# Attention scores and softmax of two tiles in every second slot of a post-norm transformer layer

### What is the reference?

```python
q = (src @ Wq + bq).reshape(B, nb, bs, H, dk)     # nb 32, bs 64, H 8, dk 128
k = (src @ Wk + bk).reshape(B, nb, bs, H, dk)
v = (src @ Wv + bv).reshape(B, nb, bs, H, dk)
scores = einsum('bnqhd,bnkhd->bhnqk', q, k) * dk ** (-0.5)
probs = softmax(scores, axis=-1)
out = einsum('bhnqk,bnkhd->bnqhd', probs, v).reshape(B, S, D)
attn = out @ Wo + bo
x = layernorm(x + attn)
x = layernorm(x + x @ sign(weight).T)
```

### What was edited?

`score_tiles(t)` gives the tiles whose scores slot t makes: t+2 and t+3 in an even slot, none in an odd one. TensorE, ScalarE, VectorE and the order of the banks follow it; on VectorE `softmax_in` of the second tile comes behind `softmax_sum` of the first, and `softmax_sum` and `softmax_out` of the second stand at the end of the slot. On ScalarE the Exp of the second tile stands behind `center(t)`.

```diff
@@ -28,7 +28,6 @@
 NST = 4
 NWF = 8
 V_AHEAD = 1
-S_AHEAD = 2
 F_BEHIND = 3
 Y_BEHIND = F_BEHIND + 1
 P_ON_PE = 4
@@ -50,6 +49,13 @@
     return ((n - 24) // 8) % 2, 2 + (n - 24) // 16, n % 8
 
 
+def score_tiles(t):
+
+    if t % 2:
+        return []
+    return [i for i in (t + 2, t + 3) if i < NT]
+
+
 def slot_chunks(t):
     lo, hi = QK_IN_SLOT.get(t, (0, 0))
     mid = min(lo + QK_FIRST, hi)
@@ -65,7 +71,7 @@
     u += [("Q1", i) for i in range(2, 8)]
     u += [("QK", n) for n in range(8, 18)] + [("S", 0)] + [("QK", n) for n in range(18, 21)] + [("S", 1)]
     u += [("QK", n) for n in range(21, 24)]
-    u += [("P", 0), ("V", 0), ("V", 1), ("P", 1), ("S", S_AHEAD)]
+    u += [("P", 0), ("V", 0), ("V", 1), ("P", 1)] + [("S", i) for i in score_tiles(0)]
     for t in range(NT):
         first, rest = slot_chunks(t)
         u += [("A", 2 * t), ("A", 2 * t + 1)]
@@ -74,8 +80,8 @@
         if 0 < t and t + 1 < P_ON_PE:
             u += [("P", t + 1)]
         u += [("QK", n) for n in first]
-        if 0 < t and t + S_AHEAD < NT:
-            u += [("S", t + S_AHEAD)]
+        if 0 < t:
+            u += [("S", i) for i in score_tiles(t)]
         u += [("O", 2 * t), ("O", 2 * t + 1)]
         if t >= F_BEHIND:
             u += [("F", 2 * (t - F_BEHIND)), ("F", 2 * (t - F_BEHIND) + 1)]
@@ -428,7 +434,8 @@
             p_transpose(0)
             v(0)
             p_transpose(1)
-            scores(S_AHEAD)
+            for i in score_tiles(0):
+                scores(i)
             for t in range(NT):
                 first, rest = slot_chunks(t)
                 attn_out(t)
@@ -438,8 +445,9 @@
                     p_transpose(t + 1)
                 for n in first:
                     qk(n)
-                if 0 < t and t + S_AHEAD < NT:
-                    scores(t + S_AHEAD)
+                if 0 < t:
+                    for i in score_tiles(t):
+                        scores(i)
                 out_proj(t)
                 if t >= F_BEHIND:
                     ffn(t - F_BEHIND)
@@ -577,7 +585,7 @@
                 first, rest = slot_chunks(t)
                 ao_evict(t)
                 if t == 0:
-                    exp(S_AHEAD)
+                    exp(2)
                 if 0 < t <= LATE_CENTER:
                     center(t - 1)
                 if t >= Y_BEHIND:
@@ -593,8 +601,8 @@
                     wf_sign(6)
                 for n in first:
                     qk_evict(n)
-                if 0 < t and t + S_AHEAD < NT:
-                    exp(t + S_AHEAD)
+                if 0 < t and score_tiles(t):
+                    exp(t + 2)
                 if t == 0:
                     wf_sign(2)
                     wf_sign(3)
@@ -604,6 +612,8 @@
                     wf_sign(7)
                 if t >= LATE_CENTER:
                     center(t)
+                if score_tiles(t):
+                    exp(t + 3)
                 for n in rest:
                     qk_evict(n)
             for t in range(NT - Y_BEHIND, LAST):
@@ -816,24 +826,29 @@
             softmax_out(1)
             p_evict(0)
             p_evict(1)
-            softmax_in(S_AHEAD)
+            softmax_in(2)
             for t in range(NT):
                 ao_evict(t)
                 if 0 < t and t + 1 < P_ON_PE:
                     p_evict(t + 1)
                 if t >= Y_BEHIND:
                     normalize(t - Y_BEHIND)
-                if 0 < t and t + S_AHEAD < NT:
-                    softmax_in(t + S_AHEAD)
+                pair = len(score_tiles(t)) > 0
+                if 0 < t and pair:
+                    softmax_in(t + 2)
                 residual1(t, 0)
-                if t + S_AHEAD < NT:
-                    softmax_sum(t + S_AHEAD)
+                if pair:
+                    softmax_sum(t + 2)
+                    softmax_in(t + 3)
                 residual1(t, 1)
                 neg_mean1(t)
-                if t + S_AHEAD < NT:
-                    softmax_out(t + S_AHEAD)
+                if pair:
+                    softmax_out(t + 2)
                 if t >= F_BEHIND:
                     residual2(t - F_BEHIND)
+                if pair:
+                    softmax_sum(t + 3)
+                    softmax_out(t + 3)
             for t in range(NT - F_BEHIND, LAST):
                 residual2(t)
                 normalize(t - 1)
@@ -908,8 +923,8 @@
             for t in range(3, NT):
                 if t < 7:
                     x_transpose(t + 9)
-                if t + S_AHEAD < NT:
-                    p_transpose(t + S_AHEAD)
+                if t + 2 < NT:
+                    p_transpose(t + 2)
                 c_transpose(t)
             for t in range(SP_STORE, LAST):
                 if t < LAST - 1:
```

### What did one profiled run look like?

One profiled execution on the slowest core, in us unless ns is written; L12 is line 12 of the kernel. 1 busy time (PEld: TensorE's weight loads), 2 busy tenths in 40 slices (PEclk: granted clock), 3 DMA queues, 4 the chain that ended last, 5 costly groups with the idle time before them and its releaser, 6 DMA issues.

```text
span 323.6 us, 5766 instructions; the slowest of 8 cores (321.2 to 323.6 us)
## 1 busy us (share of the span) xinstructions
PE 306.6 (95%) x1848; PEld 154.9 (48%) x1848; DVE 159.6 (49%) x355; ACT 154.1 (48%) x293; POOL 67.4 (21%) x74
## 2 busy tenths in 40 slices
PE   4788999999999999999999999999999999998991
PEld 2534885444555444444444444444444444444440
DVE  2503422246477662361715562351715778665564
ACT  0403322122598745536444745536444764674453
POOL 0791008930000010101001402121111331320000
PEclk9999999999999999999999999999999999999997
DMA  5799999999999588632334433330333474533224
GB/s 147 180 166 293 165 176 161 165 169 175 166 164 189 105 156 146 150 66 19 147 65 128 101 133 65 130 68 8 124 65 101 97 180 148 130 67 97 88 76 194
DMA packets 58012, 41.79 MB, mean 129 GB/s; under 512 B 47464, under 2 KB 47488, under 8 KB 57984
## 3 DMA queue, kind: packets, MB, share of 16 engines
q0 software_dynamic: 10176, 25.69, 37.2%
q1 hardware_dynamic: 47808, 15.75, 24.2%
HBM read 34.09 MB, written 8.39 MB: 131 GB/s over the span
## 4 chain that ended last, share of the span: by engine, by line
PE 87%; DMA 7%; POOL 2%; DVE 1%; issue 1%; ACT 1%; DVEq 0%; SPq 0%; ACTq 0%; POOLq 0%
PE pb L298 26%; PE pb L367 18%; PE pb L328 17%; PE pb L391 16%; DMA row<-x 7%; PE pb L281 4%; PE pb L353 2%; PE pb L316 2%; POOL wq_sb L970 1%; PE pb L253 1%; PE pb L339 1%; PE pb L378 1%; DVE row L760 0%; ACT ao L501 0%; DVE row L779 0%
## 5 line engine op out<-in xcount | busy, mean ns | idle before, releaser
L367 PE MATMUL pb<-wo_sb,ao 128*128 128x512 bf16 x256 | 58.0, 380 | 1.3 <-ACT ao L501 1.3
L328 PE MATMUL pb<-wv_sb,xfm 128*128 128x512 bf16 x256 | 57.9, 379 | 0.0
L298 PE MATMUL pb<-xfm,wk_sb 128*128 128x512 bf16 x256 | 56.7, 379 | 0.0
L391 PE MATMUL pb<-swt_sb,cT 128*128 128x512 bf16 x240 | 53.9, 379 | 0.0
L962 POOL TENSOR_TENSOR row<-row,bo_bc 128x1024 f32<-128x1024 f32 x16 | 37.4, 2351 | 67.9 <-DVE pn L712 44.2
L298 PEld LDWEIGHTS pb<-xfm,wk_sb 128*128 128x128 bf16 x256 | 24.9, 98 | 29.6
L367 PEld LDWEIGHTS pb<-wo_sb,ao 128*128 128x128 bf16 x256 | 23.9, 98 | 28.9 <-issue 1.4
L328 PEld LDWEIGHTS pb<-wv_sb,xfm 128*128 128x128 bf16 x256 | 24.4, 98 | 26.4
L391 PEld LDWEIGHTS pb<-swt_sb,cT 128*128 128x128 bf16 x240 | 23.5, 98 | 28.3
L468 ACT ACTIVATE k_fm<-pb,bcol 128x512 bf16<-128x512 f32 x24 | 16.5, 687 | 40.4 <-PE pb L298 40.4
L519 ACT ACTIVATE r1c<-row,nm 128x1024 bf16<-128x1024 f32 x16 | 18.4, 1151 | 33.3 <-DVE nm L731 33.3
(11 more groups left out here) (73 smaller groups left out, 300.2 us busy)
## 6 DMA issues: line engine op xcount, KB each, us to landing
row<-x POOLq DMA_DIRECT2D x12, 512.0 KB, 5.0
y<-row POOLq DMA_DIRECT2D x12, 512.0 KB, 3.0
row<-x SPq DMA_DIRECT2D x4, 512.0 KB, 7.5
wq_sb<-wq POOLq DMA_DIRECT2D x8, 256.0 KB, 9.4
wk_sb<-wk POOLq DMA_DIRECT2D x1, 2048.0 KB, 31.0
wv_sb<-wv POOLq DMA_DIRECT2D x1, 2048.0 KB, 43.9
wo_sb<-wo POOLq DMA_DIRECT2D x1, 2048.0 KB, 56.0
stg<-x POOLq DMA_DIRECT2D x8, 256.0 KB, 30.7
```

Source lines behind the costliest of these rows:

```text
L298: mm = e.matmul(bank[:, :], wt[:, k * D + m * 128: k * D + (m + 1) * 128], xfm[g % 2][:, k * 512:(k + 1) * 512], start=(k == 0), stop=(k = ...
L328: mm = e.matmul(bank[:, :], xfm[g % 2][:, k * 512 + j * 128: k * 512 + (j + 1) * 128], wv[:, k * D + hf * 512: k * D + (hf + 1) * 512], st ...
L367: mm = e.matmul(bank[:, :], ao[t % 2][:, k * 128:(k + 1) * 128], wo[:, k * D + hf * 512: k * D + (hf + 1) * 512], start=(k == 0), stop=(k ...
L391: mm = e.matmul(bank[:, :], cT[t % NCT][:, k * 128:(k + 1) * 128], swt[:, k * D + hf * 512: k * D + (hf + 1) * 512], start=(k == 0), stop= ...
```

### How fast was the old version?

| | before |
|---|---|
| time, median of 3 (us) | 326.64 (326.31 to 327.17) |
| profiled execution, its own time (us) | 325.33 |
| its span on the slowest core (us) | 323.6 |
| spans of the 8 cores (us) | 321.2 to 323.6 |
| granted clock of the cores, mean | 0.992 to 0.997 |
| TensorE busy | 306.6 us, 95% of the span |
| VectorE busy | 159.6 us, 49% |
| ScalarE busy | 154.1 us, 48% |
| GpSimd busy | 67.4 us, 21% |
| TensorE's share of the chain that ended last | 87% |

### Did it help?

The kernel now needs 1.4% more time.

| | before | changed kernel |
|---|---|---|
| time, median (us) | 326.66 (326.31 to 327.17) | 330.97 (330.54 to 332.57) |
| ratio to before, 95% interval | | 1.0139 (1.0108 to 1.0169) |
| profiled execution, its own time (us) | 325.33 | 330.93 |
| its span on the slowest core (us) | 323.6 | 329.3 |
| TensorE busy | 306.6 us, 95% | 308.6 us, 94% |

The change costs 4.3 us (by the interval of the ratio, 3.5 to 5.5). The work is the same: TensorE is busy for 2.0 us more and VectorE for 0.4 us less; the order is what costs. The last row of the table leaves out the loads at the start, which put the start of the loop anywhere from 75.9 to 80.3 us on the eight cores: it runs from the value projection of tile 0 (78.60 before, 80.26 after) to the first matmul of the last F (313.03 and 318.89). The loop is 4.2 us longer, nearly the whole difference.

A forecast was written before the change was run, and what follows sets the result against it. The prediction took TensorE to bound the slots of the loop. Its terms, 2.6 + 0.7 + 2.2 - 1.4 = 4.1 us, gave 330.7 us, range 327.6 to 332.4.

The forecast's parts named there:

- TensorE bounds the loop: Whole loop: TensorE is busy for 95% of the span, and one slot follows the next with hardly a gap.
- In slots 10 and 12: Output projection of the next slot: VectorE's ao ends near 281.2, TensorE wants it at about 280.1; 1.1 us stall each.
- Slots 4, 6 and 8: These even slots were said to be covered by QK chunks, so no loss was counted for them.
- slot 2: This even slot has two QK chunks behind it and was said to lose about 0.7 us.
- The second Exp waits for the first pn in slot 0: Slot 0, ScalarE: the second Exp reuses pexp, waits for pn to 95.6, and holds ScalarE's ao behind it.
- Slot 0 costs 2.6 us: Short slot 0: ao moves from 93.27 to 98.9, while the fifth matmul was due at 96.3; 2.6 us lost.
- The pairing saves 1.4 us: Scores on TensorE: seven pairs save seven entries and perhaps some way out, about 0.2 us each, 1.4 us in all.
- The named way to the other side: Pair saves 0.4 us (2.8 in all), VectorE closes gaps, only slot 0 stalls, 2 us: 325.8 us; chance of faster 0.13.

### Why was the prediction right?

The prediction said 330.7 us, in 327.6 to 332.4; the kernel took 330.97 us against 326.66.

In what follows "the loop" runs from the first value projection to the first matmul of the last feed-forward product, and a loss in slot t+1 is what the pair of slot t causes there.

The main cause of the 4.3 us is the place of one VectorE instruction. In an even slot VectorE runs two softmaxes, and the bias on `ao` of the next tile stood behind both, while the output projection needs it at its fifth matmul. With that `ao` alone moved ahead of the second tile's sum, the kernel took 327.20 us against 327.44 of the kernel before on the same chip (ratio 0.9996, 0.9983 to 1.0009), where the changed kernel had a ratio of 1.0139, and its loop was 4.2 us shorter, 234.4 against 238.6; the four waits for `ao`, 3.5 us as the profile counts them and 4.2 us with what TensorE needs to get going again, were gone.

Point by point:

- *TensorE bounds the loop, so a delay there is paid in full.* Right. The loop grew by 4.2 us, the time by 4.3.
- *In slots 10 and 12 the second softmax pushes `ao` back, and TensorE stalls for 1.1 us each.* Right: the fifth matmul of tile 13's output projection came 1.10 us late, that of tile 11's 1.11. The method was to take VectorE's chain of the old timeline, push in the durations that it showed for the moved instructions, and set the end beside the matmul that needs it. Its end was right to 0.02 us: `ao` forecast to end near 281.2 ended at 286.20, in a slot that started 5.00 us later. The fifth matmul was due 0.15 us later than forecast, and TensorE started 0.15 us after `ao` ended, which the forecast left out; these two cancel.
- *Slots 4, 6 and 8 are covered by QK chunks, and slot 2 loses about 0.7 us.* Right: no wait stands behind the first three, and slot 3 lost 0.66 us (the fifth matmul at 120.65, where 119.14 + 0.85 was due).
- *The second Exp waits for the first pn in slot 0.* Right as part of the chain, and small: with a second buffer for the exponentials the loop was 1.5 us shorter (329.61 us, ratio 1.0074), and the stalls in slots 11 and 13 stayed.
- *Slot 0 costs 2.6 us, by one chain on VectorE and through the Exp to `ao`.* Right. `ao` was forecast to end at 98.9 in the old timeline; it ended at 100.53 in a slot 1 that started 1.67 us later, so at 98.86. Against the old kernel the fifth matmul came 2.74 us late, and slot 1 was 2.7 us longer.
- *The pairing saves 1.4 us.* The price is right, the count is not. The price of the way into the scores rested on 0.213 us a matmul, which the rows don't give: the value projection's sixteen take 3.45 us from start to start where no scores follow, 0.216 each. So the scores cost 0.10 us to enter, not 0.14, and the way out another 0.12; a pair in the loop saves 0.22 us (0.47 for scores alone, 0.25 for a second tile's) where about 0.2 was forecast. Six pairs give 1.3 us. The first pair's second tile is made ahead of the loop, where the attention output started 0.66 us behind the scores of one tile and 0.67 us behind those of two; it takes a whole 0.47 us out of slot 1. But that lies ahead of the wait for `ao` there, whose end VectorE sets, and is lost in it. With scores in pairs and one softmax to a slot it does count: that loop was 232.61 us, 1.82 us less than before, and the kernel took 325.70 us, 1.7 less than the one before beside it (ratio 0.9953, 0.9934 to 0.9972).

So by what was measured 2.7 + 0.7 + 2.2 - 1.3 = 4.3 us, and by the forecast 2.6 + 0.7 + 2.2 - 1.4 = 4.1 us. The mechanism was right, and its terms were right to about 0.1 us each.

One thing was luck. The forecast had no wait for a PSUM bank. The banks are taken again eight uses later, and in slot 1 one of them held TensorE for 1.5 us, 1.67 with the restart, until VectorE had moved the scores of tile 3. It cost nothing here, because `ao` came later still: the chain of work that ended last runs through VectorE and one Exp from 90.72 to 100.54, and TensorE stood at the fifth matmul for 1.38 us with the bank wait behind it. Where `ao` is on time the bank wait shows: with `ao` alone moved forward the loop is still 1.8 us longer than the 232.61 us of the loop without either wait. With the second tile's maxima and subtraction moved ahead of the first residual in slot 0 the bank wait was gone, and the loop (237.22 us) gave back 1.41 us, which is the 1.39 us by which VectorE's chain to `ao` was shorter, and not the 1.67.

The named way to the other side was that a pair saves 0.4 us and that VectorE closes its gaps, so that only slot 0 stalls. A pair saves 0.22. And there was little to close: in slot 12, between the first maxima and `ao`, one gap above 0.17 us is left, of 0.47 us ahead of the first residual, where VectorE waits for TensorE's output projection; the others are the 0.17 us between two dependent instructions.

### What carries over to other kernels?

Before work is batched on the bounding engine, write down the queue of each engine that follows it over the batched and the next slot, and look for the instruction whose result the bounding engine needs soonest; it belongs ahead of work that nobody waits for. A helper engine that is half idle on average can still be late at one instruction. With banks in rotation, also count eight uses on from every bank that is now emptied later: here that was 1.67 us, and it came into the open once `ao` was on time. A wait in a list of waits is not yet a cost; ask the chain that ended last whether it lies on it, before its length is added to others.

### What did the runs show of the hardware?

Scores are matmuls on half the columns of the array (128x64 weights), all others use 128x128. Weight loads of TensorE, before in slot 12 and then changed kernel in slot 12:

```profile
264.36 3.17 PEld L328 LDWEIGHTS pb<-wv_sb,xfm 128*128 128x128 bf16 x16
267.96 0.33 PEld L316 LDWEIGHTS pb<-k_fm,q_fm 128*64 128x64 bf16 x16 [0.42 <-issue]
268.33 3.13 PEld L367 LDWEIGHTS pb<-wo_sb,ao 128*128 128x128 bf16 x16
```

```profile
272.95 0.58 PEld L322 LDWEIGHTS pb<-k_fm,q_fm 128*64 128x64 bf16 x32 [0.42 <-issue]
273.58 3.14 PEld L373 LDWEIGHTS pb<-wo_sb,ao 128*128 128x128 bf16 x16
```

Elsewhere in these slots a weight load starts 0.05 to 0.2 us ahead of its matmul. At the change of shape it starts with it: the load sits idle for 0.42 us ahead of the scores, once for 16 matmuls and once for 32, and that of O starts at 268.33 with its matmul as well. The Trainium skill, "TensorEngine Tiling (Array Packing)", section "Key Properties", says that changing the tiling mode drains TensorE. The rows fit it, as at both changes the load no longer runs ahead; the drain itself they don't show. They price a way in and out at 0.22 us of TensorE's time, the 0.47 of scores alone less the 0.25 of a second set.

The DMA transposes of x have less room than the kernel before showed. There, on core 2, the last of the third group started 26.8 us after the first value projection, and the QK chunk that needs it 32.5 us after. In the profile with the pairing alone, on core 6, that chunk was due at 32.2 us, but the transpose started only at 29.1 (110.63 against 81.55) and the chunk at 33.5. The transposes ahead of it vary from core to core in one execution: the first two took 8.6 us on core 6, 9.1 on core 0 and 10.3 on core 4. There the wait was longest, 2.5 us, the chunk's sixteen matmuls then took 5.30 us in place of 3.6, and the loop 236.94 us, 4.3 more than on cores 0 and 5. Three of the eight cores didn't wait. It isn't a matter of that kernel alone: a wait of 0.97 us at the same chunk stands on core 7 of the kernel with only slot 0's maxima and subtraction moved. What lengthens the transposes, and how much of the pairing's gain this takes in other executions, stays open.
